# Maxima of two PSUM banks in one VectorE operation, a new order in the last slots, masks by TensorE alone, filler rows by one indirect DMA

## The chip, the cores and the metric

The kernel runs on one core of one Trainium2 chip. The metric is the device time of one execution, in microseconds; lower is better. A core has TensorE (PE in the profile), VectorE (DVE), ScalarE (ACT), GpSimd (POOL) and SyncE (SP), which run their own instruction streams and wait for one another on semaphores.

## What is computed

One transformer layer over 16 sequences of 256 tokens with 128 channels: causal attention with 16 heads of 8 channels, two layer norms, and a feed-forward part in which each token goes to the best 2 of 14 experts. Cut to what matters here:

```python
scores = jnp.einsum('bhqd,bhkd->bhqk', q, k) * (1.0 / np.sqrt(HD))
scores = scores * causal - (1.0 - causal) * NEG
attn = jax.nn.softmax(scores, axis=-1)
out = jnp.einsum('bhqk,bhkd->bhqd', attn, v).transpose(0, 2, 1, 3).reshape(b, t, d)
x = out @ w_proj + b_proj + resid           # then layer norm, add x, layer norm: x2
probs = jax.nn.softmax(x2 @ gate_w.T, axis=-1)
top2_p, top2_i = jax.lax.top_k(probs, 2)    # each token goes to two of 14 experts
hh = gelu(jnp.einsum('nd,edf->nef', x2, w1) + b1)
all_out = jnp.einsum('nef,efd->ned', hh, w2) + b2
result = clip(x2 + w0 * out0 + w1 * out1)   # then a last layer norm
```

## The kernel before

The kernel has two parts and a passage between them.

**The batch steps.** A loop over t from 0 to 21 (`run`, 16 sequences and a pipeline 6 deep) is written out on every engine. In step t, sequence t is loaded and projected to queries and keys (`project`, split in three bf16 parts by `split` and two casts), sequence t-2 has its row maxima taken, sequences t-3 and t-4 their scores and exponentials (eight units, each two heads), their weighted values (`values`, four quads of four heads) and the normalised heads, sequence t-5 its two layer norms and its gate, and sequence t-6 its routing: a rank for each token, and four indirect DMAs that scatter its rows into `sorted_rows` by expert. A step has eight slots, u from 0 to 7. In each engine's program the order of the work is the order in which it is written; there is no scheduler. A wait therefore holds up everything behind it on its engine.

**Maxima.** TensorE multiplies queries by keys into two PSUM banks, M[0] and M[1], one for each row tile a (64 rows of the stacks each), and adds the causal mask by four more matmuls (L1193). VectorE takes the maxima of each bank with an operation of its own (`reduce`, L904, 128 x 512 elements). `M_UNITS` lists 12 of them in a step, in pairs of the two banks. TensorE starts the next pair only after both banks of the last one have been reduced (`after(pe, m_reduced, ...)`). When all 12 are done, VectorE makes `shift` (L1010, L1012), TensorE turns it (L1256), ScalarE copies it out, and a DMA puts it beside the queries; the scores of the next step need it.

**Masks of the scores.** Units with an odd n are masked by TensorE: four matmuls (L1160) behind the four of the scores. Units with an even n are masked after the exponential, by two `affine_select` of GpSimd (L628); `values` waits for these on `masked`.

**The end of a step.** In slot 6 TensorE turns x2 (L1325) and the normalised heads (L1330). In slot 7 it does, in this order, scores, the gate's logits (L1251), the transpose of `shift` (L1256), a quad of values (L1213) and the output projection (L1335). VectorE takes the two best logits (L1018, L1021), then adds projection and residual to y (L1027), and starts the next step with the counts of the routing, the statistics of y and the first maxima. GpSimd's own stream has, for each step: the variance of y to the power -1/2 (L639, L641), the scatters (L649), the lowest part of queries and keys (`part_l`, L656), x + bias (L667), the second variance and centre (L616 to L621), the masks of an even unit, x + beta (L633). ScalarE needs the centre for x2 (L755).

**The passage.** The experts' regions in `sorted_rows` have to be filled up to whole tiles of 128 rows. After the counts are known (L1344), SyncE and ScalarE each load seven row numbers into registers and issue seven DMAs of 128 filler rows (`pad_experts`, L427, L428; 64.5 KB each). SyncE then waits for the scatters and the fillers and loads the first tiles (L535).

**The tiles.** 78 tiles of 128 rows go through two expert layers (`run_tiles`), their results are scattered, and 8 chunks are combined and normalised (`run_chunks`). The change leaves this part as it is.

## Time and profile before

| | us |
|---|---|
| median of 3 runs | 512.94 (512.66 to 518.31) |
| the profiled execution | 511.46 |
| its span, first to last instruction | 509.6 |

| engine | busy us | share of the span |
|---|---|---|
| TensorE | 367.0 | 72% |
| VectorE | 319.2 | 63% |
| GpSimd | 299.2 | 59% |
| ScalarE | 275.3 | 54% |

The page gives each engine's busy time, the granted clock of TensorE in 40 slices, and the costliest groups of instructions with the idle time before them and what ended it. The timeline gives instructions in order of time. A share over the whole span is a mean over parts with different limits, so the parts are read one by one. Ends of matmuls are modelled. Step t=13 runs from about 181 to 197.5 us, the last step with maxima ends at about 281, and the first tile starts at 333 us.

### The profile page before, as it was taken

Reading aid. Unit: us, or ns where it says so; the run is one execution under the profiler, and the core shown is the slowest. Engines: PE = TensorE matmul, PEld = TensorE weight load, DVE = VectorE, ACT = ScalarE, POOL = GpSimd, SP = SyncE. Lnnn points to the kernel's source line nnn. Section 1 sums busy time; section 2 is a strip of 40 time slices with the busy share of each in tenths; the row PEclk is TensorE's granted clock in tenths of the full one; section 3 lists DMA queues with packets and bytes.
Section 4 is the critical chain, followed back from the end, with each engine's and each line's share of the span. In section 5 each row is a group of like instructions: output and inputs, shape, how many; then the busy total and the mean of one; then the engine's idle time right before and its main releaser. Section 6 shows DMA issues by size and latency. Waiting matters only on the chain. (4 is left out here: it accounts for less than half of the span.)

```text
span 509.6 us, 12935 instructions
## 1 busy us (share of the span) xinstructions
PE 367.0 (72%) x4098; PEld 262.1 (51%) x4098; DVE 319.2 (63%) x1107; ACT 275.3 (54%) x672; POOL 299.2 (59%) x468
## 2 busy tenths in 40 slices
PE   4458888887888778888787773077777777789760
PEld 2234555555555455555454442067666666675750
DVE  6355777779777887788777444445455455451392
ACT  2105667766676666766565732056566656552064
POOL 6502354786677766776667775325655556655183
PEclk9857999999999999999899955568999999989895
DMA  3612276653323322332100100332222222220752
GB/s 108 156 28 62 75 211 180 175 102 92 83 76 87 91 83 70 102 80 77 46 28 22 34 17 31 95 73 74 72 74 71 76 73 78 76 78 6 228 174 94
DMA packets 74143, 44.08 MB, mean 87 GB/s; under 512 B 12849, under 2 KB 69955, under 8 KB 74076
## 3 DMA queue, kind: packets, MB, share of 16 engines
q1 hardware_dynamic: 65864, 33.17, 24.5%
q0 software_dynamic: 4544, 8.44, 5.1%
q10 hardware_dynamic: 3668, 1.66, 1.3%
q8 instruction: 33, 0.54, 0.5%
q14 instruction: 34, 0.28, 0.2%
HBM read 18.61 MB, written 12.43 MB: 61 GB/s over the span
## 5 line engine op out<-in xcount | busy, mean ns | idle before, releaser
L904 DVE TENSOR_REDUCE row_max<-M 128x2 f32<-128x512 f32 (+1 forms) x192 | 122.8, 680 | 25.9 <-PE M L1193 25.7
L712 ACT ACTIVATE probs<-S 128x768 f32<-128x768 f32 x128 | 102.2, 813 | 56.0 <-PE S L1152 27.6
L677 POOL DMA_INDIRECT results<-y_rows x78 | 78.3, 1003 | 67.0 <-DVE y_rows L1105 47.2
L628 POOL TENSOR_SCALAR_AFFINE_SELECT probs<-probs 128x256 f32<-128x256 f32 x128 | 50.1, 416 | 56.9 <-ACT probs L712 56.8
L649 POOL DMA_INDIRECT sorted_rows<-x,row_no x64 | 64.9, 1014 | 28.7 <-DVE row_no L961 15.5
L1187 PE MATMUL M<-k_stack,q_stack 64*128 64x128 bf16 (+1 forms) x512 | 40.1, 259 | 44.6 <-DVE row_max L904 38.7
L802 ACT ACTIVATE hT<-S,probs 128x128 f32<-128x128 f32 x156 | 52.2, 383 | 22.7 <-PE S L1369 17.8
L1376 PE MATMUL M<-probs,hT 128*128 128x128 f32 x312 | 51.8, 290 | 13.2 <-DVE y_rows L1105 12.0
L1096 DVE COPY probs<-experts 128x642 f32 x78 | 45.5, 585 | 24.6 <-DVE y_rows L1105 13.2
L1213 PE MATMUL O<-probs,diag 128*32 128x256 f32 (+1 forms) x1024 | 58.6, 350 | 0.5 <-DVE row_chosen L944 0.5
L1369 PE MATMUL S<-rows_t,probs 128*128 128x128 f32 x312 | 51.8, 291 | 5.5 <-issue 4.3
L1376 PEld LDWEIGHTS M<-probs,hT 128*128 128x128 f32 x312 | 42.3, 197 | 18.5 <-issue 17.7
L1187 PEld LDWEIGHTS M<-k_stack,q_stack 64*128 64x128 bf16 x512 | 16.2, 98 | 63.5 <-DVE row_max L904 55.0
L1369 PEld LDWEIGHTS S<-rows_t,probs 128*128 128x128 f32 x312 | 43.9, 203 | 7.5 <-issue 7.4
L1105 DVE TENSOR_TENSOR y_rows<-M,probs 128x128 f32<-128x128 f32 x78 | 22.1, 283 | 39.3 <-PE M L1376 19.3
L1152 PE MATMUL S<-q_stack,k_stack 64*128 64x256 bf16 (+1 forms) x512 | 43.9, 253 | 0.7 <-DMA q_stack<-shift_t 0.7
L1213 PEld LDWEIGHTS O<-probs,diag 128*32 128x32 f32 x1024 | 28.0, 114 | 22.3 <-issue 9.0
L1193 PE MATMUL M<-ident_fold,mask_m 64*128 64x128 bf16 (+1 forms) x384 | 32.0, 247 | 0.0
L656 POOL TENSOR_TENSOR diag<-rest,diag 128x512 bf16<-128x512 f32 x16 | 18.6, 1163 | 16.3 <-ACT diag L726 13.3
L812 ACT ACTIVATE diag<-ident,wgt 128x128 f32<-128x128 f32 x64 | 26.8, 419 | 0.0
L1221 PE MATMUL G<-ident,heads_t 128*128 128x128 f32 x128 | 21.9, 296 | 5.8 <-ACT heads_t L744 4.8
L1362 PE MATMUL G<-ident,rows 128*128 128x128 f32 x39 | 12.3, 317 | 18.3 <-DMA rows<-sorted_rows 16.1
(188 smaller groups left out, 699.9 us busy)
## 6 DMA issues: line engine op xcount, KB each, us to landing
q_stack<-diag SPq DMA_DIRECT2D x96, 64.0 KB
rows<-sorted_rows SPq DMA_DIRECT2D x78, 64.5 KB
k_stack<-diag SPq DMA_DIRECT2D x78, 64.0 KB
xin<-in_L_attn_target_dram SPq DMA_DIRECT2D x16, 128.0 KB, 2.4
xres<-in_L_attn_target_dram SPq DMA_DIRECT2D x16, 128.0 KB, 2.3
q_stack<-results SPq DMA_DIRECT2D x8, 256.0 KB, 3.2
k_stack<-results SPq DMA_DIRECT2D x8, 256.0 KB, 3.9
out_dram<-probs SPq DMA_DIRECT2D x8, 256.0 KB, 2.3
```

Source lines behind the costliest of these rows:

```text
L628: last = pool.affine_select(out=diag, in_=diag, compare_op=ALU.is_ge, fill=0.0, base=0, pattern=[[0, 2], [1, P]], channel_multiplier=-1)
L649: pool.indirect_dma_start(sorted_rows, bass.IndirectOffsetOnAxis(ap=row_no[:, q * 2 * TT + n:q * 2 * TT + n + 1], axis=0), x2[:, q, n % 2, ...
L677: pool.indirect_dma_start(results, bass.IndirectOffsetOnAxis(ap=y_rows[:, slot, D:ROW].bitcast(U32), axis=0), y_rows[:, slot, 0:D], None, ...
L712: act.activation(probs[:, n].rearrange("p (a q) -> p a q", a=2), S[n % 2][:, :].rearrange("p (a q) -> p a q", a=2)[:, :, 0:T + P], ACT.Exp ...
L802: act.activation(hT[:, (s - 2) % HR, f], hidden[s % 2 * FC + f], ACT.Gelu, bias=expert_now[:, (s - 2) % XR, AT_B1 + f:AT_B1 + f + 1]).then ...
L904: dve.tensor_reduce(row_max[:, (r - 2) % R, a, g0:g0 + ng, half], M[a][:, :].rearrange("p (h k) -> p h k", h=ng), X, ALU.max).then_inc(m_r ...
L1096: dve.tensor_copy(expert_now[:, q], experts[:, bass.ds(e * SIZE, SIZE)]).then_inc(expert_ready, 1)
L1152: last = pe.matmul(S[n % 2][:, 512 * a + at:512 * a + at + nq], k_stack[rows, b, n, half * P:half * P + P], q_stack[rows, b, n, T - nq:T], ...
L1187: pe.matmul(M[a][:, j * keys:j * keys + keys], q_stack[rows, b, g0 + j, half * P:half * P + P], k_stack[rows, b, g0 + j, 0:keys], start=(j ...
L1213: last = pe.matmul(O[32 * j:32 * j + 32, at + T - nq:at + T], v_aug[:, b, half, h], probs[:, h // 2, (h % 2) * (T + P) + of:(h % 2) * (T + ...
L1369: pe.matmul(hidden[s % 2 * FC + f], expert_now[:, (s - 2) % XR, f * P:f * P + P], rows_t[:, (s - 2) % HR], start=True, stop=True).then_inc ...
L1376: last = pe.matmul(M[s % 2][:, 0:D], hT[:, (s - 4) % HR, f], expert_now[:, (s - 4) % XR, AT_W2 + f * D:AT_W2 + f * D + D], start=(f == 0), ...
```

## The change

1. **One maximum operation for both banks.** `M_both` is one tensor of 1024 columns; `reduce` reads it whole. 6 operations of 128 x 1024 a step take the place of 12 of 128 x 512, and TensorE signals `m_ready` once for a pair.

2. **Masks.** All units of the scores are masked by TensorE; the `affine_select` and the semaphore `masked` are gone.

3. **Orders.** On TensorE in slot 7: `shift` is turned ahead of the gate, and the projection stands ahead of the quad of values. On VectorE `ys` stands ahead of `split`. On GpSimd x + bias moves from slot 3 to slot 5 and x + beta from 4 to 6.

4. **Filler rows.** A region's 128 fillers are 8 pieces of 16 rows; 14 x 8 = 112 partitions hold one piece's first row number each (`pad_at`), and one indirect DMA of GpSimd writes them, 8,256 bytes for each. It stands behind the first of the last four scatters. VectorE sums the counts in a wide form (`seen_wide`) for it in the last step, and a second small matmul turns them. Four small operations of VectorE (`place_pieces`) prepare the row numbers three steps earlier, and `pad` now shares the buffer of the tiles' rows.

```diff
-        M_UNITS = []
-        for p in range(NP // 2):
...
+        M_UNITS = [(1, 0, 2), (1, 2, 2), (0, 0, 4), (1, 4, 2), (1, 6, 2), (0, 4, 4)]
...
-                    dve.tensor_reduce(row_max[:, (r - 2) % R, a, g0:g0 + ng, half],
-                                      M[a][:, :].rearrange("p (h k) -> p h k", h=ng), X, ALU.max).then_inc(m_reduced, 1)
+                    dve.tensor_reduce(row_max[:, (r - 2) % R, :, g0:g0 + ng, half],
+                                      M_both[:, :].rearrange("p (a h k) -> p a h k", a=2, h=ng), X, ALU.max).then_inc(m_reduced, 1)
...
-                if n % 2:
-
-                    for c in range(2):
...
+                for c in range(2):
+                    for a in range(2):
...
-                pe.wait_ge(masked, NP // 2 * s + k + 1)
...
-                    s, n = s_unit(t, u)
-                    if on(s) and n % 2 == 0:
-                        pool.wait_ge(exp_done, NP * s + n + 1)
...
-            act.wait_ge(pad_rows_done, 1)
-            act.wait_ge(iotas, 6)
-            pad_experts(act, range(0, ACT_PADS))
...
-            sp.wait_ge(pad_rows_done, 1)
-            pad_experts(sp, range(ACT_PADS, E))
...
+                        if t == B + 5 and n == 0:
+                            pool.wait_ge(pad_at_done, 1)
+                            pool.wait_ge(iotas, 6)
+                            pool.indirect_dma_start(sorted_rows, bass.IndirectOffsetOnAxis(ap=pad_at[0:E * PIECES, 0:1], axis=0),
+                                                    pad[0:E * PIECES].rearrange("p j d -> p (j d)"), None).then_inc(pieces_sent, 16)
...
+                        if t == B + 5:
+                            dve.tensor_reduce(seen_wide[:, :, :], both[:, q].rearrange("p k e -> p e k")[:, :, None, :].broadcast_to(
+                                [P, E, PIECES, TT + 1]), X, ALU.add).then_inc(seen_widened, 1)
...
+            pe.wait_ge(seen_widened, 1)
+            pe.matmul(G[:, 0:E], ones_bf[:, :], seen[B % 2], start=True, stop=True)
+            pe.matmul(G[0:E * PIECES, E:E + 1], seen_wide[:, :, :].rearrange("p e j -> p (e j)"), ones_bf[:, 0:1], start=True, stop=True).then_inc(counts_ready, 1)
```

Where the orders change, the programs read as follows. First TensorE at the end of step t=13 and the beginning of the next; `mask_s` is the mask of the scores, `mask_m` that of the maxima. Before:

```order
L1160 MATMUL S<-ident_fold,mask_s 128x2x64 x4
L1251 MATMUL M<-gate_t,x2T 128x14 x2
L1256 MATMUL M<-ident_bf,shift 64x128
L1213 MATMUL O<-probs,diag 32x256 x4
L1213 MATMUL O<-probs,diag 32x128 x4
L1335 MATMUL G<-wproj,heads_n_t 128x128 x2
L1152 MATMUL S<-q_stack,k_stack 128x256 x2
L1152 MATMUL S<-q_stack,k_stack 128x128 x2
L1187 MATMUL M<-k_stack,q_stack 128x256 x4
L1193 MATMUL M<-ident_fold,mask_m 128x2x64 x4
```

The same place of the changed kernel:

```order
L1247 MATMUL M<-ident_bf,shift 64x128
L1252 MATMUL M<-gate_t,x2T 128x14 x2
L1310 MATMUL G<-wproj,heads_n_t 128x128 x2
L1210 MATMUL O<-probs,diag 32x256 x4
L1210 MATMUL O<-probs,diag 32x128 x4
L1153 MATMUL S<-q_stack,k_stack 128x256 x2
L1153 MATMUL S<-q_stack,k_stack 128x128 x2
L1159 MATMUL S<-ident_fold,mask_s 128x2x64 x4
L1186 MATMUL M<-k_stack,q_stack 128x256 x4
L1192 MATMUL M<-ident_fold,mask_m 128x2x64 x4
```

The projection now stands right behind the gate and the values behind it, and the scores of an even unit carry four mask matmuls more ahead of the first maxima.

Second, VectorE in the middle of a step; `rest` is the residue of the split, `ys` the first layer norm's result. Before:

```order
L904 TENSOR_REDUCE row_max<-M 128x2 x2
L955 SCALAR_TENSOR_TENSOR yg<-y,moments,gamma_all 128x128 x2
L961 TENSOR_REDUCE row_no<-row_chosen 128x4
L904 TENSOR_REDUCE row_max<-M 128x4 x2
L875 TENSOR_TENSOR rest<-G,diag 128x512
L972 SCALAR_TENSOR_TENSOR ys<-yg,rstd,x_beta 128x128 x2
L904 TENSOR_REDUCE row_max<-M 128x2 x2
```

The same place of the changed kernel:

```order
L909 TENSOR_REDUCE row_max<-M 128x2x2
L961 SCALAR_TENSOR_TENSOR yg<-y,moments,gamma_all 128x128 x2
L967 TENSOR_REDUCE row_no<-row_chosen 128x4
L909 TENSOR_REDUCE row_max<-M 128x2x4
L975 SCALAR_TENSOR_TENSOR ys<-yg,rstd,x_beta 128x128 x2
L864 TENSOR_TENSOR rest<-G,diag 128x512
L909 TENSOR_REDUCE row_max<-M 128x2x2
```

Each pair of maxima has become one operation, and `ys` and `rest` have changed places.

Third, GpSimd over one step. Before, the two masks stand between the second layer norm's centre and x + beta, and four more (x4) and two more (x2) behind:

```order
L649 DMA sorted_rows<-x,row_no 59264x129 x2
L656 TENSOR_TENSOR diag<-rest,diag 128x512
L667 TENSOR_TENSOR x_bproj<-xres,bproj_all 128x256
L616 TENSOR_SCALAR var_eps<-moments 128x2
L617 TENSOR_SCALAR neg_mean<-moments 128x2
L619 TENSOR_TENSOR rstd<-var_eps,minus_half 128x2
L621 TENSOR_TENSOR centre<-neg_mean,rstd 128x2
L628 AFFINE_SELECT probs<-probs 128x2x128 x2
L633 TENSOR_TENSOR x_beta<-xres,beta_all 128x256
L649 DMA sorted_rows<-x,row_no 59264x129 x2
L628 AFFINE_SELECT probs<-probs 128x2x128 x4
```

The same place of the changed kernel:

```order
L635 DMA sorted_rows<-x,row_no 59264x129 x2
L647 TENSOR_TENSOR diag<-rest,diag 128x512
L611 TENSOR_SCALAR var_eps<-moments 128x2
L612 TENSOR_SCALAR neg_mean<-moments 128x2
L614 TENSOR_TENSOR rstd<-var_eps,minus_half 128x2
L616 TENSOR_TENSOR centre<-neg_mean,rstd 128x2
L635 DMA sorted_rows<-x,row_no 59264x129 x2
L660 TENSOR_TENSOR x_bproj<-xres,bproj_all 128x256
L619 TENSOR_TENSOR x_beta<-xres,beta_all 128x256
```

The centre now follows the lowest part at once; x + bias and x + beta come behind the second pair of scatters.

## Rows read from the trace of the kernel before

**Rows 1.** The page, granted TensorE clock in 40 slices of 12.7 us.

```profile
PEclk9857999999999999999899955568999999989895
```

**Rows 2.** Busy time by stretch: us, engines' busy us, clock, DMA share, GB/s.

```profile
66.00:265.00 199.00, 166.69 (x2428) 107.42 (x2424) 159.99 (x524) 133.26 (x248) 138.65 (x247) 0.98 0.38 100
...
333.00:509.60 176.60, 123.41 (x846) 106.71 (x846) 87.39 (x320) 94.69 (x339) 95.65 (x102) 0.92 0.31 90
```

**Rows 3.** Groups of instructions by form, VectorE, 66 to 265 us: busy, mean, idle before.

```profile
L904 DVE TENSOR_REDUCE row_max<-M 128x2 f32<-128x512 f32 x96 | 61.2, 678 | 4.7 <-PE M L1193 4.6 <-issue 0.2
...
L875 DVE TENSOR_TENSOR rest<-G,diag 128x512 f32<-128x512 f32 x11 | 7.4, 675 | 0.0
...
L1027 DVE TENSOR_TENSOR y<-G,x_bproj 128x256 f32<-128x256 f32 x13 | 5.5, 425 | 10.1 <-PE G L1335 10.0
...
L1018 DVE MAX8 top_v_all<-M 128x8 f32<-128x14 f32 x24 | 3.1, 171 | 17.1 <-PE M L1251 13.7 <-issue 3.4
```

**Rows 4.** Timeline, one batch step: start, duration, engine, line, operation, idle before.

```profile
182.10 1.27 DVE L904 TENSOR_REDUCE row_max<-M 128x2 f32<-128x512 f32 x2
...
189.85 0.58 ACT L744 COPY heads_t<-O 128x512 f32<-128x512 f32 x1 [1.31 <-PE O L1213]
...
195.23 0.62 PE L1251 MATMUL M<-gate_t,x2T 128*128 128x14 f32 x4
...
195.88 0.26 DVE L1018 MAX8 top_v_all<-M 128x8 f32<-128x14 f32 x2 [1.27 <-PE M L1251]
...
195.95 0.86 PE L1213 MATMUL O<-probs,diag 128*32 128x256 f32 x16
...
196.47 0.17 DVE L1021 FIND_INDEX8 top_i<-top_v_all,M 128x8 uint32<-128x14 f32 x1
...
196.74 0.71 PE L1335 MATMUL G<-wproj,heads_n_t 128*128 128x128 f32 x4
...
197.49 0.42 DVE L1027 TENSOR_TENSOR y<-G,x_bproj 128x256 f32<-128x256 f32 x1 [0.84 <-PE G L1335]
...
197.78 0.27 PE L1193 MATMUL M<-ident_fold,mask_m 64*128 64x128 bf16 x4
...
198.00 0.15 PEld L1160 LDWEIGHTS S<-ident_fold,mask_s 64*128 64x128 bf16 x4
...
198.57 1.27 DVE L904 TENSOR_REDUCE row_max<-M 128x2 f32<-128x512 f32 x2
```

**Rows 5.** Timeline, first step without maxima.

```profile
287.26 0.75 POOL L667 TENSOR_TENSOR x_bproj<-xres,bproj_all 128x256 f32<-128x256 f32 x1
...
287.97 0.24 POOL L616 TENSOR_SCALAR var_eps<-moments 128x2 f32<-128x2 f32 x1
...
289.64 0.88 ACT L755 ACTIVATE x<-ys,centre,rstd 128x128 f32<-128x128 f32 x2 [1.07 <-POOL centre L621]
...
292.66 1.51 PE L1213 MATMUL O<-probs,diag 128*32 128x256 f32 x16
...
294.10 1.23 PE L1335 MATMUL G<-wproj,heads_n_t 128*128 128x128 f32 x4
...
295.37 0.42 DVE L1027 TENSOR_TENSOR y<-G,x_bproj 128x256 f32<-128x256 f32 x1 [1.83 <-PE G L1335]
```

**Rows 6.** Timeline, from the last routing step to the first expert tile.

```profile
318.92 0.19 DVE L949 TENSOR_REDUCE both<-both 128x14 bf16<-128x42 bf16 x1
...
320.05 0.96 POOL L649 DMA_INDIRECT sorted_rows<-x,row_no  x1 [2.30 <-DVE row_no L961]
...
323.84 0.96 POOL L649 DMA_INDIRECT sorted_rows<-x,row_no  x1 [0.30 <-issue]
324.41 3.98 SPq L428 DMA_DIRECT2D sorted_rows<-pad  x4
...
331.24 14.04 SPq L535 DMA_DIRECT2D rows<-sorted_rows  x13
...
333.20 0.45 PE L1362 MATMUL G<-ident,rows 128*128 128x128 f32 x1 [10.90 <-DMA rows<-sorted_rows]
```

More of the change, by code:

```diff
@@ L206, in transformer_layer @@
         wgt = sb("wgt", [P, NT, 2])
-        rows = sb("rows", [P, XR, ROW])
+        assert PIECE <= XR + YR
+        tile_rows = sb("tile_rows", [P, XR + YR, ROW])
+        rows = tile_rows[:, 0:XR]
+        y_rows = tile_rows[:, XR:XR + YR]
+        pad = tile_rows[:, 0:PIECE]
         rows_t = sb("rows_t", [P, HR, P])
@@ L225, in transformer_layer @@
         S = [ps(f"S{i}", [P, 1024]) for i in range(2)]
-        M = [ps(f"M{i}", [P, 512]) for i in range(2)]
+        M_both = ps("M", [P, 1024])
+        M = [M_both[:, 512 * i:512 * i + 512] for i in range(2)]
         O = ps("O", [P, 512])
@@ L621, in body @@
                         pool.tensor_tensor(centre2[:, :], neg_mean2[:, :], rstd2[:, :], ALU.mult).then_inc(centred2, 1)
[L622 to L631 removed]
+                    if u == 6 and on(t - 4):
                         after(pool, ys_done, t - 4)
@@ L660, in body @@
                         more_constants()
-                    if u == 3 and on(t - 4):
+                    if u == 3 and t == 4:
+                        clear_pad()
+                    if u == 5 and on(t - 4):
                         if t == 4:
@@ L962, in body @@
                                           row_chosen[:, :, :, :].rearrange("p i k e -> p (i k) e"), X, ALU.add).then_inc(row_ready, 1)
-                reduce(4)
-                reduce(5)
-                if on(t) and not early(t):
-                    split(t, r)
+                reduce(2)
                 if on(t - 5):
@@ L974, in body @@
                     last.then_inc(ys_done, 1)
-                reduce(6)
-                reduce(7)
+                if on(t) and not early(t):
+                    split(t, r)
+                reduce(3)
                 if on(t - 5):
@@ L1181, in maxima @@
                         pe.wait_ge(shift_copied, t - 2)
-                after(pe, m_reduced, NM * (t - 2) + pair[0])
+                after(pe, m_reduced, NM * (t - 2) + i)
                 for j in range(ng):
@@ L1285, in body @@
                         turn_x(t, r, lap)
-                    if m_pair(u) and on(t - 2):
-                        maxima(t, r, m_pair(u))
+                    if u < NM and on(t - 2):
+                        maxima(t, r, u)
                     if u == 4 and on(t - 4):
@@ L1309, in body @@
                         turn_heads(t, 1)
+                    if u == 7 and on(t - 4):
+                        pe.wait_ge(on_copied, t - 3)
+                        for i in range(TT):
+                            last = pe.matmul(G[:, i * P:i * P + P], heads_n_t[:, i * P:i * P + P], wproj[:, :],
+                                             start=True, stop=True)
+                        last.then_inc(proj_ready, 1)
                     if pv_quad(t, u) and on(pv_quad(t, u)[0]):
@@ L1331, in body @@
                         last.then_inc(on_turned, 1)
-                    if u == 7 and on(t - 4):
-                        pe.wait_ge(on_copied, t - 3)
-                        for i in range(TT):
-                            last = pe.matmul(G[:, i * P:i * P + P], heads_n_t[:, i * P:i * P + P], wproj[:, :],
-                                             start=True, stop=True)
-                        last.then_inc(proj_ready, 1)
             run(pe, body)
```

114 lines of the change are left out of this document (54 added, 60 removed).

## The prediction

> **What bounds the kernel now.** I read the busy time by stretch first. From 66 to 265 us, the batch steps at full width, VectorE is busy 160.0 us of 199 (80%), and TensorE shows 166.7, whose ends are modelled; GpSimd 138.7 [rows 2]. Two engines are near their limit, so no single one bounds the stretch, and I followed one step in the timeline. It takes 16.47 us, from the first pair of maxima at 182.10 to the next one at 198.57 [rows 4]. Through the six pairs of maxima VectorE goes from operation to operation with short waits; the last 4 us are another thing. The gate starts at 195.23, VectorE waits 1.27 us for it, then 0.84 us for the projection, which stands behind a quad of values of 0.86 us [rows 4]. Over the stretch these two waits add up to 17.1 + 10.1 us, while all the waits before the maxima of 128x2 make 4.7 us [rows 3].
>
> From 281 us there are no maxima, and the step is a chain of small operations: the second variance waits behind x + bias on GpSimd (0.75 us from 287.26, var_eps from 287.97), ScalarE waits 1.07 us for the centre, and y waits 1.83 us for a projection that stands behind 1.51 us of values [rows 5]. Then comes the passage: the last scatter is issued from 323.84, SyncE's last four fillers take from 324.41 to 328.39, the first tile is loaded from 331.24 and TensorE starts at 333.20, after 10.90 us idle [rows 6]. The tiles, 176.6 us from 333.00, contain nothing of the change [rows 2].
>
> **The change, part by part.**
>
> *Maxima.* One operation of 512 elements shows a mean of 678 ns, and a pair occupies VectorE for 1.27 us, since the second starts before the first one's recorded end [rows 3, 4]. The trace has no 1024-element operation. An estimate from two VectorE operations on PSUM: 675 ns at 512 elements (rest), 425 ns at 256 (y) [rows 3], 0.98 ns an element, so 0.68 + 0.50 = 1.18 us. That is 0.09 us less than a pair, 0.54 us for the six of a step. The bounds: no gain (1.27), or twice 0.09. No overlap between banks is given up, because TensorE waited for both banks before.
>
> *What of it counts.* The saving counts while VectorE leads. The first three operations carry it through (0.27 us). Then ScalarE's copy of the heads (189.85) waits 1.31 us for the values [rows 4], and the heads' transposes, behind which the last maxima's matmuls stand, wait for it; these come earlier only by what the maxima ahead of them moved, so the second half of the saving is mostly turned into waits before the last maxima. I take 0.27 us of 0.54 up to the gate.
>
> *Masks by TensorE.* Weights for four mask matmuls take 0.15 us [rows 4]; four even units a step make 0.6 us more on TensorE. Two lie in the path: that of the unit before x2 is turned (0.12 to 0.15), and that ahead of the first maxima of the next step. The others lie beside VectorE's work; without that cover they would cost 0.15 each. On GpSimd eight operations a step vanish. It is no bound at 70%, but its order is freed; I give this nothing in the full steps and count it in the narrow ones. `ys` ahead of `rest` and the later x + bias are worth nothing in a full step: the lowest part of queries and keys has a whole step before the maxima need it, and y comes last.
>
> *The end of a step.* Now y needs gate and projection only. From the gate at 195.23: the two best and their indices end at 196.64 (196.47 + 0.17), the projection about as early, so y starts from 196.7 instead of 197.49 [rows 4]. But TensorE still has to do the values, the scores and the first maxima's matmuls, in all the same work. Their mask ended at 198.05 (197.78 + 0.27) [rows 4], with 0.15 for the new mask 198.20. VectorE, 1.08 us after y's start (197.49 to 198.57), would be ready at 197.8. So the next maxima start at about 198.2: the engines change places, and of 0.8 us that y gains 0.4 is left.
>
> A full step thus gains 0.27 - 0.12 + 0.4 = 0.55 us. Thirteen steps have all parts (t = 5 to 17): 7.2 us. Three earlier ones (t = 2 to 4) have the maxima but no y; 0.3 each: 0.9 us.
>
> *The narrow steps.* In t = 18 the projection loses 1.51 us of values ahead of it, and x2 gains about 1.1 us: x + bias (0.75) and a mask are gone from before the variance, and ScalarE's wait was 1.07 [rows 5]. y is 2.6 us earlier. In t = 19 the values of the last sequence, then their heads, set the end; they wait for matmuls that now stand behind the moved values, so they gain less (1.6), but the projection follows sooner. t = 20 is one serial chain that keeps the lead. I take 2.6 us for the three. This loses its sense if values rather than y set the end of t = 18; then it is 1.1.
>
> *The passage.* Before, scatter 1 is issued at 320.05, the fourth from 323.84 to 324.80, and fillers last until 328.39 [rows 6]. Now `seen_wide` comes first: 128 x 336 elements read; the nearest row is a sum of 42 elements in 0.19 us [rows 6], and 294 more at 0.98 ns make it 0.48 us, so scatter 1 starts at 320.5. The filler DMA takes one place of 1.26 us among the scatters (320.05 to 323.84 are three places); the fourth is issued by 324.80 + 0.48 + 1.26 = 326.5. A bound for its data: 14 fillers took SyncE and ScalarE some 8 us; the same bytes now go out in 112 long rows instead of 1,792. If they take 2 to 5 us from 323.7, all has landed between 327.7 and 328.7. SyncE has its block words by then, so the first load starts at about 328.3 instead of 331.24: 2.9 us.
>
> The Trainium skill ("DMA: Bandwidth & Descriptors", the anatomy of one DMA) gives 2.0 us + bytes/436e3 for one DMA of GpSimd; for 112 x 8,256 bytes its estimate is 4.1 us, and the first load would start some 0.3 us earlier. The Trainium skill ("SBUF — State Buffer", on DVE blocking DMAs) also speaks against the move: VectorE's copies can hold up descriptors that GpSimd writes, those of SyncE and ScalarE not; as VectorE's operations of that stretch are short, by that rule the passage would lose under 0.5 us. No row here shows either.
>
> *Sum.* 7.2 + 0.9 + 2.6 + 2.9 = 13.6 us. The profiled execution took 511.46 us and its span 509.6; 511.46 - 13.6 = 497.9. The median of the runs is 1.5 us above the profiled one: 512.94 - 13.6 = **499.3 us**.
>
> **The rivals.**
>
> *TensorE keeps its time.* If its matmuls, not VectorE, set the length of a full step, the shorter maxima give nothing and the four masks cost up to 0.6 us. For it: TensorE shows 84% busy [rows 2], and after the change it leads into the next step. Against it: it waits for the maxima before most pairs. The full steps then gain 0.1 us, the rest 5.5: about 506 us. Chance 0.24.
>
> *The step is looser than I think.* The whole 0.54 us of the maxima and the whole 0.8 us of y count, because freed GpSimd brings x2 earlier as well: 1.1 us a step, 14.3 + 0.9 + 5.5 = 20.7: 492 us. Chance 0.16.
>
> *The filler DMA is slow.* If GpSimd makes descriptors by 516-byte rows, 1,792 of them at 0.96 us for 128 [rows 6] take 13.4 us, all ahead of three scatters. The first load then starts near 340, 9 us later than before, and the gain shrinks to 1.7 us: 511 us. Chance 0.04.
>
> *Slower: the clock.* TensorE's granted clock is 0.98 in the full steps and half in the slices from 280 us [rows 1, 2]. Sixteen matmuls of the values take 0.86 us at 2.4 GHz and 1.51 at 1.2 GHz [rows 4, 5], a factor of 1.75. A full step with 13.8 us of TensorE (166.7 / 199 x 16.47) would need about 24, 7.7 us more. Were the denser matmuls answered by a fall to the lower level, two such steps would eat the gain, and from three on the kernel is slower, near 520 us. For it: more matmuls in less time. Against it: the clock fell where TensorE had less to do (after 281 us) and stayed up in the busiest stretch. Chance 0.04.
>
> **How the numbers follow.** My forecast has 0.52, the rivals 0.24, 0.16, 0.04 and 0.04. My case's own range is 495 to 503: the maxima's bounds (none to twice 0.09 each, half of it on the path in 16 steps) are -4.3 and +4.3 us. With the rivals on both sides that I keep, 491 to 508. Faster by over 2% means under 502.7, and 2% is about what a measurement of this kernel can tell from no change: the forecast and the loose step, 0.68. Within 2%: 0.28. Slower by over 2%: 0.04.
>
> **What would show it.** One maximum operation of 1.15 to 1.22 us, 96 times. A step of 15.8 to 16.0 us; y's wait for the projection gone or under 0.2 us, and in its place a wait of 0.2 to 0.5 us before the first maxima for L1192. The centre no longer behind x + bias; y of t = 18 some 2.6 us earlier relative to its step. No ScalarE or SyncE fillers, and TensorE starts tiles 10 us or less after the last routing sum. The prediction is wrong if the maxima take 1.27 us, if a step stays above 16.3 us, if the filler DMA occupies GpSimd for more than 2 us, or if the clock falls before 250 us.

## The result

The changed kernel took 522.1 us (median of 16 runs, 516.2 to 529.6) where the kernel before took 513.8 (16 runs, 511.3 to 519.0): a ratio of 1.012 [1.009, 1.015]. That is less than 2%, but clear of the noise. Executions fall into a faster and a slower state, and the ratios, here and below, are of the faster ones alone; these medians are over all. The forecast was 499.3 us. The profiled execution took 523.3 us, 11.9 more than the profiled one before where the medians differ by 8.3, so the table shows somewhat more loss than the medians.

| stretch (read from the starts of y and of the first tile) | before | after | difference | forecast |
|---|---|---|---|---|
| start to y of t = 4 | 65.6 | 64.4 | -1.2 | -0.9 |
| y of t = 4 to y of t = 17, 13 full steps | 215.2 | 230.6 | **+15.4** | -7.2 |
| to y of t = 20, narrow steps | 27.1 | 25.6 | -1.5 | -2.6 |
| to the first tile, passage | 25.3 | 22.6 | -2.7 | -2.9 |
| tiles and end | 176.4 | 178.4 | +2.0 | 0 |

All of the loss but 2.0 us in the tiles lies in the full steps. The start and the passage went as forecast; the narrow steps gained 1.1 us less.

### The profile page after: what moved, and what is told of

Its sections match the earlier page's. It is cut to its first block and busy times, and to the rows that moved or that the text cites. A ratio compares the mean times of both kernels' runs of the same rounds, so it can differ in the third digit from the quotient of the medians.

```text
span 521.6 us, 13082 instructions
## 1 busy us (share of the span) xinstructions
PE 384.7 (74%) x4355; PEld 283.0 (54%) x4355; DVE 322.2 (62%) x1001; ACT 274.3 (53%) x672; POOL 252.9 (48%) x341
## 5 line engine op out<-in xcount | busy, mean ns | idle before, releaser
L909 DVE TENSOR_REDUCE row_max<-M 128x4 f32<-128x1024 f32 (+1 forms) x96 | 117.1, 1220 | 42.6 <-PE M L1192 34.9
L670 POOL DMA_INDIRECT results<-tile_rows x78 | 78.1, 1002 | 64.7 <-DVE tile_rows L1106 46.6
L1375 PE MATMUL M<-probs,hT 128*128 128x128 f32 x312 | 56.9, 311 | 13.8 <-DVE tile_rows L1106 11.6
L792 ACT ACTIVATE hT<-S,probs 128x128 f32<-128x128 f32 x156 | 52.8, 386 | 26.9 <-PE S L1368 19.5
L1097 DVE COPY probs<-experts 128x642 f32 x78 | 48.1, 617 | 24.8 <-DVE tile_rows L1106 13.4
L1368 PE MATMUL S<-rows_t,probs 128*128 128x128 f32 x312 | 56.0, 309 | 8.1 <-issue 5.5
L1375 PEld LDWEIGHTS M<-probs,hT 128*128 128x128 f32 x312 | 47.3, 217 | 19.3 <-issue 18.1
L1368 PEld LDWEIGHTS S<-rows_t,probs 128*128 128x128 f32 x312 | 47.7, 219 | 10.5 <-issue 10.3
L1106 DVE TENSOR_TENSOR tile_rows<-M,probs 128x128 f32<-128x128 f32 x78 | 22.0, 283 | 39.4 <-remote 22.2
L625 POOL TENSOR_SCALAR var_eps<-moments 128x2 f32<-128x2 f32 x16 | 3.6, 227 | 73.3 <-DVE moments L945 73.3
L1159 PE MATMUL S<-ident_fold,mask_s 64*128 64x128 bf16 x512 | 37.3, 226 | 0.0
L1153 PEld LDWEIGHTS S<-q_stack,k_stack 64*128 64x128 bf16 x512 | 16.7, 97 | 19.3 <-issue 16.3
```

The costliest lines, as they stand in the source:

```text
L670: pool.indirect_dma_start(results, bass.IndirectOffsetOnAxis(ap=y_rows[:, slot, D:ROW].bitcast(U32), axis=0), y_rows[:, slot, 0:D], None, ...
L792: act.activation(hT[:, (s - 2) % HR, f], hidden[s % 2 * FC + f], ACT.Gelu, bias=expert_now[:, (s - 2) % XR, AT_B1 + f:AT_B1 + f + 1]).then ...
L909: dve.tensor_reduce(row_max[:, (r - 2) % R, :, g0:g0 + ng, half], M_both[:, :].rearrange("p (a h k) -> p a h k", a=2, h=ng), X, ALU.max).t ...
L1097: dve.tensor_copy(expert_now[:, q], experts[:, bass.ds(e * SIZE, SIZE)]).then_inc(expert_ready, 1)
L1153: last = pe.matmul(S[n % 2][:, 512 * a + at:512 * a + at + nq], k_stack[rows, b, n, half * P:half * P + P], q_stack[rows, b, n, T - nq:T], ...
L1159: last = pe.matmul(diag, mask_s[rows, c], ident_fold[rows, None, :].broadcast_to([TILE, 2, TILE]), start=False, stop=True, skip_group_chec ...
```

## The profile after

The page's clock slices, beside [rows 1]: single eights where there were nines.

```profile
PEclk9998999998989998989986986559889889799895
```

Busy time by stretch, beside [rows 2] (the second stretch holds the tiles):

```profile
66.00:265.00 199.00, 163.98 (x2457) 109.40 (x2453) 153.61 (x426) 124.70 (x234) 96.04 (x142) 0.96 0.38 98
343.20:521.60 178.40, 130.05 (x846) 115.20 (x846) 89.62 (x320) 94.96 (x339) 95.53 (x102) 0.86 0.31 88
```

VectorE by form in the same 199 us, beside [rows 3]:

```profile
L909 DVE TENSOR_REDUCE row_max<-M 128x4 f32<-128x1024 f32 x46 | 56.0, 1216 | 15.9 <-PE M L1192 11.0 <-remote 2.8 <-issue 2.1
L909 DVE TENSOR_REDUCE row_max<-M 128x8 f32<-128x1024 f32 x23 | 28.2, 1225 | 5.4 <-PE M L1192 2.5 <-issue 2.1
...
L1014 DVE SCALAR_TENSOR_TENSOR shift<-row_max,shift 128x32 bf16<-128x32 f32 x11 | 6.5, 587 | 0.4
...
L1029 DVE TENSOR_TENSOR y<-G,x_bproj 128x256 f32<-128x256 f32 x11 | 4.5, 408 | 0.2 <-issue 0.2
...
L1020 DVE MAX8 top_v_all<-M 128x8 f32<-128x14 f32 x22 | 2.9, 171 | 20.5 <-PE M L1252 20.5
```

The maxima cost what was forecast (1.22 us, 96 times in the kernel), and y no longer waits. But MAX8 waits more than before (20.5 us in 11 steps against 17.1 in 12), and the maxima have new waits: 15.9 + 5.4 = 21.3 us over both forms, against 9.3 before. VectorE and TensorE are both **less** busy than before. Nothing became the bound by its work; something makes both wait.

The start of y in the first steps, and GpSimd's scatters between them (timeline):

```profile
64.37 0.42 DVE L1029 TENSOR_TENSOR y<-G,x_bproj 128x256 f32<-128x256 f32 x1 [1.60 <-PE G L1310]
...
79.91 0.40 DVE L1029 TENSOR_TENSOR y<-G,x_bproj 128x256 f32<-128x256 f32 x1
...
85.95 1.24 POOL L635 DMA_INDIRECT sorted_rows<-x,row_no  x1 [2.19 <-DVE row_no L967]
87.49 0.96 POOL L635 DMA_INDIRECT sorted_rows<-x,row_no  x1 [0.30 <-issue]
...
97.02 0.41 DVE L1029 TENSOR_TENSOR y<-G,x_bproj 128x256 f32<-128x256 f32 x1
```

The first step takes 15.54 us (before: 81.59 - 65.59 = 16.00), which is the forecast's 0.5 us less. It is the only full step without a scatter. The next one takes 17.11, and from there they are 17.1 to 17.8 us, or 17.8 to 18.9 where the clock falls to its lower level within them (before: 16.2 to 16.7, and 17.7 in the one with such a fall). The scatters are where the two kernels part. What stands beside the first pair of scatters in a later step:

```profile
229.90 0.28 PE L1192 MATMUL M<-ident_fold,mask_m 64*128 64x128 bf16 x4
...
230.52 0.96 POOL L635 DMA_INDIRECT sorted_rows<-x,row_no  x1 [0.31 <-issue]
...
231.44 1.23 DVE L909 TENSOR_REDUCE row_max<-M 128x4 f32<-128x1024 f32 x1 [0.70 <-PE M L1192]
```

The maxima's matmuls end at 230.18, and VectorE, idle from 230.74, starts only at 231.44. The end of the same step, which answers to [rows 4]:

```profile
235.29 1.07 POOL L635 DMA_INDIRECT sorted_rows<-x,row_no  x1 [0.17 <-issue]
235.39 0.87 ACT L748 ACTIVATE x<-ys,centre,rstd 128x128 f32<-128x128 f32 x2
...
236.66 0.96 POOL L635 DMA_INDIRECT sorted_rows<-x,row_no  x1 [0.30 <-issue]
...
236.70 0.27 PE L1159 MATMUL S<-ident_fold,mask_s 64*128 64x128 bf16 x4
...
236.91 0.44 PE L1328 MATMUL M<-ident,x 128*128 128x128 f32 x2
...
238.16 0.81 ACT L705 ACTIVATE probs<-S 128x768 f32<-128x768 f32 x1 [1.90 <-PE S L1159]
...
238.86 0.37 ACT L753 COPY x2T<-M 128x256 f32<-128x256 f32 x1
...
239.28 0.62 PE L1252 MATMUL M<-gate_t,x2T 128*128 128x14 f32 x4 [1.17 <-ACT x2T L753]
...
239.94 0.26 DVE L1020 MAX8 top_v_all<-M 128x8 f32<-128x14 f32 x2 [2.15 <-PE M L1252]
...
240.61 0.41 DVE L1029 TENSOR_TENSOR y<-G,x_bproj 128x256 f32<-128x256 f32 x1
```

The masked scores end at 236.70 + 0.27 = 236.97, and ScalarE, idle and waiting for exactly them, starts at 238.16, 1.19 us later. Elsewhere in these timelines that gap is about 0.1 us. TensorE itself is not held: its next group, x2's transposes, starts at 236.91. (The ends of matmuls are modelled, so a lag is as exact as they are.) The same stretch before shows where its scatters stood (with names as in [rows 4]):

```profile
194.27 1.07 POOL L649 DMA_INDIRECT sorted_rows<-x,row_no  x1 [0.17 <-issue]
...
195.65 0.96 POOL L649 DMA_INDIRECT sorted_rows<-x,row_no  x1 [0.30 <-issue]
...
197.38 0.59 ACT L781 COPY heads_t<-O 128x512 f32<-128x512 f32 x1 [0.45 <-PE O L1213]
```

There the third scatter starts 3.2 us ahead of y (197.49), here 5.3 us. Part of that distance is the delay itself, so it is also read from the start of x (ACT L755 and L748): there 1.55 us behind it (192.72), here 0.10 us ahead of it (235.39). There x2's transposes had been seen by ScalarE at 194.81; late came only the values (end 195.95 + 0.86 = 196.81, seen at 197.38), and nobody needed them sooner.

The passage, beside [rows 6]:

```profile
331.71 0.49 DVE L955 TENSOR_REDUCE seen_wide<-both 128x112 bf16<-128x336 bf16 x1
...
333.12 0.96 POOL L635 DMA_INDIRECT sorted_rows<-x,row_no  x1 [2.69 <-DVE row_no L967]
...
334.38 0.94 POOL L640 DMA_INDIRECT sorted_rows<-tile_rows,pad_at  x1 [0.30 <-issue]
...
338.18 0.95 POOL L635 DMA_INDIRECT sorted_rows<-x,row_no  x1 [0.30 <-issue]
...
341.21 4.10 SPq L528 DMA_DIRECT2D tile_rows<-sorted_rows  x5
...
343.19 0.45 PE L1361 MATMUL G<-ident,tile_rows 128*128 128x128 f32 x1 [7.82 <-DMA tile_rows<-sorted_rows]
```

`seen_wide` takes 0.49 us (forecast 0.48) and the filler DMA one place of 1.25 us; TensorE's wait for the first tile is 7.82 us where it was 10.90.

## The experiments

The theories. **S**: beside GpSimd's indirect DMAs, TensorE's completions reach the waiting engines late, and the change moved the scatters to where that is waited for. **M**: the mask matmuls added to the even units are on the path. **C**: the clock alone. **O**: the moved `x_bproj` and `x_beta` stand in the way. All ratios are to the kernel before, run beside each on the same chip.

**late.** Scatters 3 and 4 moved from slots 4 and 5 to slot 6, behind x2's turning.

```diff
-            return {3: (0,), 4: (1,), 5: (2,), 6: (3,)}.get(u, ()) if t >= B + 4 else {2: (0,), 3: (1,), 4: (2,), 5: (3,)}.get(u, ())
+            return {3: (0,), 4: (1,), 5: (2,), 6: (3,)}.get(u, ()) if t >= B + 4 else {2: (0,), 3: (1,), 6: (2, 3)}.get(u, ())
...
+                        if n == 2 and t < B + 4:
+                            pool.wait_ge(x2T_ready, t - 4)
```

> The changed kernel, but GpSimd issues the third and fourth scatter of a step only after x + beta (slot 6) and after TensorE has turned x2 (a wait for x2T_ready). Theory S (in the changed kernel the scatters come earlier because the masks are gone from GpSimd, and TensorE's completions, which come late beside two scatters, now hold up the turning of x2 and the gate): the 0.7 to 1.2 us a step of that place come back, about 510 us against 522. Theory M (the matmuls of the masks load TensorE and that makes the step longer): no difference, 522. Theory C (the clock's drops alone): 515 to 522, with a step between drops still at 17.4 us.

Measured: 0.995 [0.991, 1.000], where the changed kernel has 1.012: most of the loss is back. From t = 15 its steps are 16.1 to 16.4 us. Those of t = 6 to 14 are not cured: one takes 16.2 us, the others 17.1 to 20.0. In most of its steps x to y takes 4.1 us as with plain DMAs (below), so moving the second pair heals the end. But from y to x most of the steps up to t = 14 take 13.0 us or more, four of them with the clock at its upper level throughout, where the changed kernel has about 12.2 at that level, and there the first pair stands (scatters at 209.62 and 210.99):

```profile
210.47 0.28 PE L1194 MATMUL M<-ident_fold,mask_m 64*128 64x128 bf16 x4
...
212.72 1.23 DVE L911 TENSOR_REDUCE row_max<-M 128x4 f32<-128x1024 f32 x1 [1.42 <-remote]
```

The maxima's matmuls end at 210.75, and VectorE, idle for 1.42 us, starts 1.97 us after them. The experiment settles the second pair alone.

**early.** The kernel before with both scatters at once in slot 4, ahead of the select and of x + beta.

```diff
-            return {3: (0,), 4: (1,), 5: (2,), 6: (3,)}.get(u, ()) if t >= B + 4 else {2: (0,), 3: (1,), 4: (2,), 5: (3,)}.get(u, ())
+            return {3: (0,), 4: (1,), 5: (2,), 6: (3,)}.get(u, ()) if t >= B + 4 else {2: (0,), 3: (1,), 4: (2, 3)}.get(u, ())
...
+                    if u != 4:
+                        mask_unit(t, u)
+                    for n in scatters(t, u) if on(t - 6) else ():
...
+                    if u == 4:
+                        mask_unit(t, u)
```

> The kernel before, with one thing moved: GpSimd issues the third and fourth scatter right behind the centre of the second layer norm, ahead of the masks of slot 4 and of x + beta. No matmul and no maximum is changed. Theory S: the scatters meet the turning of x2 as in the changed kernel, +0.5 to +1.2 us in each of 12 steps, 519 to 527 us. Theories M and C: 513 us, as before.

Measured: 1.050 [1.044, 1.055], more than expected. Steps of 18.4 to 19.9 us, from an edit that moves nothing but two DMAs (slot 4's select and x + beta come behind them; TensorE waits for a select 0.2 us in all, as before). Its waits from 66 to 265 us:

```profile
DVE top_v_all L1024 <- PE M L1257: 26.1, 10, 3.2
...
DVE y L1033 <- PE G L1341: 17.0, 11, 2.2
```

2.6 us a step for the gate and 1.5 for the projection, against 1.4 and 0.8 before. The scatters' place alone can cost 5%, the falls of the clock that go with it included.

**masks.** The kernel before with every mask on TensorE, the selects gone.

```diff
-                    if on(s) and n % 2 == 0:
-                        pool.wait_ge(exp_done, NP * s + n + 1)
...
...
-                if n % 2:
```

> The kernel before, with the masks alone changed: all units of the scores masked by TensorE, none by GpSimd; orders, maxima and fillers as before. Theory S: the masks' absence from GpSimd moves the scatters forward; x + bias and x + beta still stand where they stood, so the shift is smaller than in the changed kernel: 515 to 522 us. Theory M: four more groups of mask matmuls of 0.15 us a step on the path, up to 0.6 us a step, 513 to 522, but with TensorE's completions no later than before. If the masks are harmless: 511 to 513.

Measured: 1.064 [1.059, 1.069]. As an isolated part the masks look ruinous, and this run alone cannot say whether by M or by S: without the selects its scatters come earlier too.

**unmask.** The reverse: the changed kernel with the even units' masks back on GpSimd.

> The changed kernel with the masks of the even units back on GpSimd and off TensorE. Theory S: the masks delay the scatters again; the merged maxima, the orders and the fillers stay, so it should come to 500 to 508 us. Theory M: also faster than 522, but with scatters at the same place relative to x2's turning. If the loss lies in the new orders or the merged maxima: 518 to 525.

Measured: 1.013 [1.008, 1.019]. The expectation of 500 to 508 us was wrong. In most steps the third scatter still starts some 5.5 us ahead of y, and in half of them within 0.1 us of x: in the new order `x_beta` stands behind the scatters, no longer ahead of them, and `x_bproj` no longer ahead of the centre. So the selects' absence is not needed to bring the scatters forward here. Which of the two moves does it is not shown; no run takes them back alone.

**direct_after** and **direct_before.** The scatters of the steps replaced by plain DMAs of the same bytes from the same queue. The rows then go to fixed places and not to their experts' regions, so these kernels leave out the sorting; the work behind is as much.

```diff
-                        pool.indirect_dma_start(sorted_rows, bass.IndirectOffsetOnAxis(
-                            ap=row_no[:, q * 2 * TT + n:q * 2 * TT + n + 1], axis=0), x2[:, q, n % 2, n // 2], None).then_inc(scattered[q], 16)
+                        pool.dma_start(flat_rows[bass.ds((4 * (t - 6) + n) * P, P)], x2[:, q, n % 2, n // 2]).then_inc(scattered[q], 16)
```

> The changed kernel, but the four scatters of a step (indirect DMAs of GpSimd, 13 to 16 steps of them) are plain DMAs of the same 128 rows each from the same GpSimd queue, to rows that are fixed beforehand, and the tiles then read those rows in order: the values computed behind the steps are another order's, the work is as much. What it tells: the one step of the changed kernel without scatters, y of t = 4 to y of t = 5, takes 15.5 us; the steps behind it 17.1 to 18.9. Theory S (GpSimd's indirect DMAs make TensorE's completions come late): if the indirect form is what does it, every step is about 15.5 us, 12 steps by about 2.3 us less than the changed kernel, so some 497 us where the kernel before has 519, ratio 0.95 to 0.97. If any DMA that GpSimd issues does it, ratio 1.00 to 1.02 as the changed kernel. Theory O (the moved x_bproj and x_beta stand beside the shift's operations) and theory C (the clock alone): also 1.00 to 1.02, steps of 17 and more with the scatters gone.

> The kernel before with the same replacement of the steps' scatters by plain DMAs. Its step without scatters takes 16.0 us (65.6 to 81.6), those with them 16.4 to 16.7. Theory S: steps of 16.0, 12 x 0.5 = 6 us less, ratio about 0.987, so that with direct_after the change itself is worth about 0.5 us a step as forecast once no scatter is beside it. Rival: nothing changes here (ratio 1.00), because before the late completions fell on nothing that anybody waited for.

Measured: 0.954 [0.946, 0.962] and 0.979 [0.972, 0.987]. The end of a step of direct_after, the same work as at 235.29 above:

```profile
64.99 0.42 DVE L1031 TENSOR_TENSOR y<-G,x_bproj 128x256 f32<-128x256 f32 x1 [1.60 <-PE G L1312]
...
80.52 0.41 DVE L1031 TENSOR_TENSOR y<-G,x_bproj 128x256 f32<-128x256 f32 x1
...
95.95 0.41 DVE L1031 TENSOR_TENSOR y<-G,x_bproj 128x256 f32<-128x256 f32 x1
...
205.57 1.19 POOL L638 DMA_DIRECT2D flat_rows<-x  x2
...
205.88 0.87 ACT L750 ACTIVATE x<-ys,centre,rstd 128x128 f32<-128x128 f32 x2
...
207.19 0.28 PE L1161 MATMUL S<-ident_fold,mask_s 64*128 64x128 bf16 x4
...
207.51 0.81 ACT L707 ACTIVATE probs<-S 128x768 f32<-128x768 f32 x1 [0.76 <-PE S L1161]
...
207.67 0.61 DVE L1016 SCALAR_TENSOR_TENSOR shift<-row_max,shift 128x32 bf16<-128x32 f32 x1
...
208.63 0.62 PE L1254 MATMUL M<-gate_t,x2T 128*128 128x14 f32 x4
...
209.29 0.26 DVE L1022 MAX8 top_v_all<-M 128x8 f32<-128x14 f32 x2 [1.01 <-PE M L1254]
```

The masked scores end at 207.47 and are used at 207.51. From x to MAX8 it is 3.41 us instead of 4.55. The first step with these DMAs is as short as the one without: 15.43 and 15.53 us. GpSimd issues as many DMAs, of as many bytes, at the same places in its program, so it is the indirect form, with all that belongs to it (a pair holds GpSimd for 2.3 us, a plain pair for 1.2). O and C fall too: `x_bproj` and `x_beta` stand where the change put them, and at the upper clock level the steps are 2 us shorter.

A typical step can now be taken apart. From y to x it takes 11.71 us before and 12.15 after, with plain DMAs 11.33 and 11.35; from x to y 4.77 and 5.29, with plain DMAs 4.96 and 4.08. Of the 2.0 us that the scatters cost a step of the changed kernel, 0.8 lie ahead of x, where the first pair stands, and 1.2 behind it. Before, they cost 0.2. Apart from one step of 20.8 us (t = 8: TensorE waits 3.5 us once for the DMA of `shift_t`, with the clock down behind it), all full steps of direct_after are 15.0 to 16.1. In the kernel before the same edit gives mostly 16.3.

**maxima.** The kernel before with one operation for both banks, alone (and with it TensorE's signal once a unit).

```diff
...
-                    dve.tensor_reduce(row_max[:, (r - 2) % R, a, g0:g0 + ng, half],
-                                      M[a][:, :].rearrange("p (h k) -> p h k", h=ng), X, ALU.max).then_inc(m_reduced, 1)
+                    dve.tensor_reduce(row_max[:, (r - 2) % R, :, g0:g0 + ng, half],
+                                      M_both[:, :].rearrange("p (a h k) -> p a h k", a=2, h=ng), X, ALU.max).then_inc(m_reduced, 1)
...
-                reduce(1)
...
```

> The kernel before with one part of the change alone: one DVE operation takes the maxima of both banks (TensorE signals once a unit). Sixteen steps of 12 operations of 0.68 us become 6 of 1.22 us, 0.8 us of VectorE less a step. The forecast's full-step term taken apart: 0 to 0.3 us a step less, since y waited 0.84 us behind it: ratio 0.99 to 1.00. Theory S: scatters stay where they are, behind the selects, so no loss: 0.985 to 1.00. Rival (the merged operation holds up what waits for M, row_max and MAX8): ratio 1.01 and more.

Measured: 0.993 [0.989, 0.997]. Steps of mostly 16.3 to 16.4 us where there were mostly 16.4 to 16.7 (three, with falls of the clock, take 17.5 to 19.8). The part is worth 0.1 to 0.3 us a step, as forecast, and its scatters start 3.1 us ahead of y, as before.

**spread2.** The changed kernel with the scatters in slots 2, 4, 6 and 7, each behind the exponentials of its slot's unit.

```diff
-            return {3: (0,), 4: (1,), 5: (2,), 6: (3,)}.get(u, ()) if t >= B + 4 else {2: (0,), 3: (1,), 4: (2,), 5: (3,)}.get(u, ())
+            return {3: (0,), 4: (1,), 5: (2,), 6: (3,)}.get(u, ()) if t >= B + 4 else {2: (0,), 4: (1,), 6: (2,), 7: (3,)}.get(u, ())
...
+                        s, k = s_unit(t, u)
+                        if t < B + 4 and on(s):
+                            pool.wait_ge(exp_done, NP * s + k + 1)
```

> The changed kernel with its scatters held apart: slots 2, 4, 6 and 7, each behind a wait for the exponentials of that slot's unit. If back-to-back pairs are the cause (a lone one held completions back by 0.3 to 0.4 us, the second of a pair by 1.5 us): steps of 16.0 to 16.5 us, ratio 0.96 to 0.985. If each scatter costs the same wherever it is: steps of 17 and more, ratio 1.00 to 1.02.

Measured: 0.980 [0.973, 0.987], steps of 16.0 to 16.5 us from t = 9. The step t = 8 takes 20.5 us; in it TensorE waits 2.7 us for the DMA of `shift_t`, as in direct_after. A first form of this kernel, spread, has no time: its waits stand also where a slot has no unit, and it deadlocks.

**hold**, **hold_late** and **masks_hold.** GpSimd waits in the even slots for the exponentials that its selects had waited for, in the changed kernel, in late and in masks.

```diff
+                    if on(s) and n % 2 == 0:
+                        pool.wait_ge(exp_done, NP * s + n + 1)
```

> The changed kernel, with GpSimd waiting in every even slot for the exponentials that its selects waited for, and nothing else: the masks stay on TensorE, so this is GpSimd's old pace without its old work. Theory S (it is where the scatters fall that costs the 1.9 us a step; the selects had held them back): the scatters come 1 to 2 us later, the lags fall on less that is waited for, steps of 16.2 to 17.0 us, ratio 0.975 to 0.995. If the masks' matmuls (4 more a unit on TensorE) or the clock cost it: ratio 1.01 as the changed kernel.

> The kernel masks (the kernel before with all masks on TensorE, 1.064 of it) with GpSimd's waits for the exponentials kept where the selects stood. Theory S: the 6.4% come back nearly whole, ratio 0.985 to 1.01. Theory M (four mask matmuls more in every second unit, on the path from S to the exponentials, about 0.3 us a unit of S): ratio stays at 1.05 to 1.065.

> The changed kernel with both remedies: the even slots' waits of hold, and the last two scatters in slot 6 behind x2's turning as in late (which gave 0.995 alone). Theory S: the better of the two or a little more, steps of about 16 us throughout, ratio 0.965 to 0.985. If a later GpSimd makes the next step's work late instead (x_bproj and x_beta wait in the same queue): ratio 1.00 and more, and y waits for x_bproj.

Measured: 1.033 [1.025, 1.040], 1.083 [1.075, 1.090] and 1.034 [1.026, 1.041]. All three expectations were wrong. In hold and masks_hold the timelines say why: in most steps the wait ahead of the third scatter had been met before GpSimd came to it. In hold:

```profile
132.22 1.07 POOL L638 DMA_INDIRECT sorted_rows<-x,row_no  x1 [0.17 <-issue]
```

The third scatter stands 5.3 to 5.6 us ahead of y in most steps of hold, as in the changed kernel, and some 7 us in masks_hold. These two runs therefore do not test a later place. That it was the selects' and `x_beta`'s own time (0.78 and 0.73 us right ahead of the scatter at 194.27) that held the scatters back before is read from the program and the timeline, not from a run. hold is slower than the changed kernel by three steps of 19.5 to 20.2 us. In the first of them a wait does hold GpSimd: 5.38 us ahead of the first scatter, and x then waits 3.20 us for the centre. The other two are not settled; the clock falls in all three. In hold_late the third scatter starts only 0.7 us ahead of y in most steps and the fourth behind it. x to y is 4.1 to 4.3 us there in seven of twelve steps, but y to x 13.4 us or more in all: as in late, what is left lies mostly ahead of x.

**masks_direct.** The kernel masks with plain DMAs in the scatters' place.

> The kernel masks (the kernel before with all masks on TensorE; 1.06 to 1.08 of it, steps of 19.1 to 20.9 us) with the steps' scatters replaced by plain DMAs of as many bytes from the same queue, as in direct_before (0.979, steps of 16.3). Theory S: steps of 16.0 to 16.6 us, ratio 0.975 to 0.995, so masks cost nothing without scatters. Theory M (the mask matmuls themselves are on the path): ratio 1.03 to 1.06, steps of 18 and more.

Measured: 0.982 [0.972, 0.991], steps of 16.3 to 16.8 us, against 0.979 for direct_before. So M falls: 6.4% in one kernel is nothing in the other, and all that differs is the form of four DMAs a step.

**spread_before.** The spacing of spread2 in the kernel before.

> The kernel before with the scatters held apart as in spread2 (slots 2, 4, 6 and 7; the changed kernel gained 3.2% by it and came to 0.980 of the kernel before). With plain DMAs in their place the kernel before gained 2.1%, so spacing can give back at most that: steps of 16.3 to 16.6, ratio 0.985 to 1.00. If 0.98 or less, the change itself is worth nothing once the scatters stand right; the forecast's 0.55 us a step says it should be 7 us slower than spread2.

Measured: 1.031 [1.023, 1.040], not the 0.985 to 1.00 expected. Its timeline shows the reason:

```profile
208.01 0.97 POOL L652 DMA_INDIRECT sorted_rows<-x,row_no  x1 [0.17 <-issue]
...
208.82 0.71 PE L1338 MATMUL G<-wproj,heads_n_t 128*128 128x128 f32 x4
...
209.29 0.96 POOL L652 DMA_INDIRECT sorted_rows<-x,row_no  x1 [0.30 <-issue]
...
211.07 0.42 DVE L1030 TENSOR_TENSOR y<-G,x_bproj 128x256 f32<-128x256 f32 x1 [2.35 <-remote]
```

In this order the projection comes last. It ends at 209.53 and y starts at 211.07, 1.5 us late. No slot is good in itself: the same slots help one order of TensorE and hurt the other.

**apart4.** The changed kernel with all four apart: slots 2, 4, 6, and slot 1 of the next step.

```diff
+            return {3: (0,), 4: (1,), 5: (2,), 6: (3,)}.get(u, ()) if t >= B + 4 else {2: (0,), 4: (1,), 6: (2,)}.get(u, ())
...
+                    if u == 1 and on(t - 7) and t <= B + 4:
+                        q = (r - 7) % R
...
```

> The changed kernel with all four scatters apart: slots 2, 4, 6 and slot 1 of the next step, since in spread2 those of slots 6 and 7 still followed each other by 1.29 us and held completions back for about 1 us, its steps being 16.0 us where a step without scatters is 15.5. Pairs as the cause: steps of 15.6 to 15.9, ratio 0.965 to 0.98. If a lone scatter costs as much as one of that pair: steps of 16.0 and more, ratio 0.98 to 0.99.

Measured: 500.0 us, 0.975 [0.967, 0.983], the lowest that computes the whole layer (not told apart from spread2) and better than both kernels. Five scatters of it:

```profile
191.36 0.98 POOL L645 DMA_INDIRECT sorted_rows<-x,row_no  x1 [0.27 <-ACT probs L715]
...
196.80 1.07 POOL L633 DMA_INDIRECT sorted_rows<-x,row_no  x1 [0.20 <-issue]
...
198.60 0.96 POOL L645 DMA_INDIRECT sorted_rows<-x,row_no  x1 [0.73 <-issue]
...
204.20 1.07 POOL L645 DMA_INDIRECT sorted_rows<-x,row_no  x1 [0.17 <-issue]
...
207.01 0.98 POOL L645 DMA_INDIRECT sorted_rows<-x,row_no  x1 [0.26 <-ACT probs L715]
```

They start 1.8 us apart or more, and its steps are 15.3 to 15.9 us: nearly what plain DMAs give. Two are longer, 16.3 us and 19.1 us (t = 8, with a wait of 2.7 us for the DMA of `shift_t`).

## Why the prediction was wrong

The third scatter's start ahead of y in a typical step, and the length of steps at the upper clock level:

| kernel | third scatter ahead of y, us | full steps, us |
|---|---|---|
| maxima | 3.1 | 16.3 to 16.5, one of 16.7 |
| before | 3.2 | 16.2 to 16.7 |
| after | 5.5 | 17.1 to 17.8 |
| early | 6.5 to 7.9 | 18.4 at the least |
| masks | 6.2 to 8.1 | 19.1 at the least |
| direct_before / direct_after | none | 16.3 / 15.4 |

The distance holds part of the delay itself, and it is no law: in late the third scatter starts 1.8 us ahead of y and most steps up to t = 14 are still 17.2 us, and spread_before loses 3.1% with it at some 3 us. As far as these runs tell, what counts is which completion the scatters meet.

**The step that failed** is one sentence on GpSimd: "its order is freed; I give this nothing in the full steps". Together with the moves of x + bias (`x_bproj`), which the prediction called worth nothing, and of x + beta (`x_beta`), which it did not price in the full steps, it was worth minus 1.5 us a step. The third and fourth scatter came 1.65 us earlier against x, onto x2's transposes and the scores ahead of the gate, and the completions beside the first pair are now waited for too. A step with scatters takes 17.5 us (six steps at the upper level) instead of the 15.5 of the step without; before it was 16.5 instead of 16.0 (direct_before's 16.3 say that 0.2 of this 0.5 is the indirect form). That makes 12 x (2.0 - 0.5) = 18 us. Against it stand the forecast's own 0.5 us in 13 steps, and the falls of the clock: the lower level shows within six of the later steps, with about 0.9 us more each, 5.1 us in all (before: one, 1.2 us). 18 - 6.5 + 5.1 - 1.2 = 15.4, as measured.

**Point by point.** *Maxima*: 1.22 us against 1.18; right, and alone worth 0.7% (maxima). With plain DMAs, though, y to x is as long in both kernels. *Masks by TensorE*: right that they cost next to nothing as work (masks_direct against direct_before); wrong that taking them from GpSimd costs nothing. *The end of a step*: right in its mechanism without scatters, and too small. A typical step of direct_after is 0.86 us shorter than one of direct_before (15.43 against 16.29), all of it between x and y, where the forecast gave 0.55 us for the whole step. Over the thirteen steps the two differ by 7.3 us (206.9 against 214.2), and the forecast said 7.2, but that is luck: direct_after has the step of 20.8 us among them. *The whole change* is worth 505.4 - 490.9 = 14.5 us without scatters, on a forecast of 13.6; that too is in part luck, since the narrow steps gain less, the passage and the tiles more. *The narrow steps*: 1.5 instead of 2.6 us. They have scatters too, and with plain DMAs both kernels need some 5 and 4 us less there, but even so the change gains only 0.5 us (22.1 against 21.5): the term was too large. *The passage*: right, 2.7 for 2.9, and the filler DMA holds GpSimd for 0.94 us.

**The rivals.** *TensorE keeps its time* is out: without scatters a typical step gains 0.86 us, not 0.1. *The looser step* (1.1 us) is not as far off as that: y gains the whole 0.8 us and more, but x comes no earlier after y (11.33 and 11.35 us), and the changed kernel as it is shows none of it. *The slow filler DMA* is out. *The clock* has a part of it, about 4 us net in the full steps and, by the lower granted clock (0.86 against 0.92 [rows 2]), perhaps the 2 us in the tiles; that would not alone have made the kernel slower. That pauses from late completions bring the falls is only argued: direct_after has two in its full steps, the changed kernel six.

No rival named the scatters, though the view of before had the sign: the copy of the heads waits 1.31 us, until 189.85, for values whose matmuls had ended at 188.64, and I took that wait for work:

```profile
187.78 0.86 PE L1213 MATMUL O<-probs,diag 128*32 128x256 f32 x16
```

**What the Trainium skill says of it.** The Trainium skill ("DMA: Bandwidth & Descriptors", section "SWDGE vs HWDGE vs iDMA") tells that GpSimd's software writes the descriptors of its DMAs, "direct and indirect", and that VectorE can lock it out of them. No run here was found to show that. The runs show another interference, in the other direction: beside an indirect DMA of GpSimd other engines' waits on TensorE are longer (1.19 us at 236.97), beside a plain one they are not (0.04 us at 207.47).

## What to carry to other kernels

Where a small DMA is issued again and again, look at its start against the completions that the path waits for, and recompute that whenever work ahead of it in its queue goes away: an engine that is no bound can still be what held a disturbance off the path. When a wait's releaser ended a microsecond before the wait did, it is a cost of its own, to be priced and not passed over. And an ablation of one part tells what the part does in that order: the masks alone cost 6%, and nothing that can be measured once four DMAs a step had another form.

## What was not expected of the hardware

- Beside two indirect DMAs of GpSimd (128 rows of 516 bytes, 0.96 to 1.07 us each, starts 1.38 us apart) the end of a matmul group is seen up to 1.2 to 2 us late: 236.97 to 238.16 in the changed kernel, 209.53 to 211.07 in spread_before, 210.75 to 212.72 in late. With plain DMAs of as many bytes from the same queue no matmul group in the full steps was seen over 0.12 us late. Alone, at 1.8 us from the next, an indirect DMA makes it 0.2 to 0.4 us (apart4: scores that end at 199.00 are seen at 199.24). Which part of it does this (the reading of the indices, or the descriptors) was not tried.
- VectorE's small shift operation (128x32) takes 587 ns in the changed kernel, and 0.61 us in direct_after, where one of GpSimd's additions of 128x256 runs beside it; at 194.42 in the kernel before it took 0.19 us, beside an indirect DMA. Why was not tried. As direct_after's steps are 15.4 us with it, it did no harm here.
- One reduction over two banks, 1,024 elements, takes 1.22 us, two over one bank each 1.27 us [rows 3, 4]: joining them gains 4%.
